# Moving the weights' scale of a quantized projection into its activations, with two products for each tile in place of three

**Trace summary.** How to read it: one execution, slowest core, us unless ns; L and a number is a source line. 1 busy time by engine, 2 the same in 40 slices (tenths; PEclk the granted TensorE clock), 3 DMA queues, 4 the chain that set the end, 5 groups by cost and what they waited for, 6 DMA issues and landing times. The chain is left out here.

```text
span 1354.9 us, 22262 instructions
## 1 busy us (share of the span) xinstructions
PE 1191.6 (88%) x6711; PEld 884.5 (65%) x6712; DVE 728.6 (54%) x1462; ACT 715.1 (53%) x1394; POOL 391.0 (29%) x365
## 2 busy tenths in 40 slices
PE   3679999354798999999998999999999689999995
PEld 2543333121346778878886777777777489999995
DVE  2423545789785776433342234243333578777772
ACT  2234444385787864543452434455344377777773
POOL 2200000378321226000001133212343245555554
PEclk9999999668898999999998999999999789999998
DMA  6000000100001033223204001101134985555543
GB/s 210 1 0 1 0 0 1 62 1 0 0 0 63 18 107 125 63 85 101 62 0 86 1 32 48 44 14 37 47 110 124 262 271 82 89 86 87 86 67 39
DMA packets 79345, 85.07 MB, mean 63 GB/s; under 512 B 15405, under 2 KB 72229, under 8 KB 79141
## 3 DMA queue, kind: packets, MB, share of 16 engines
q1 hardware_dynamic: 56610, 52.08, 13.6%
q0 software_dynamic: 16608, 27.08, 10.4%
q10 hardware_dynamic: 6050, 4.99, 1.2%
HBM read 52.79 MB, written 31.33 MB: 62 GB/s over the span
## 5 line engine op out<-in xcount | busy, mean ns | idle before, releaser
L1901 POOL DMA_INDIRECT out<-eo,zw x78 | 131.6, 1688 | 117.2 <-DMA out<-eo,zw 98.7
L74 PE MATMUL ex_h<-zxH,w1c 128*128 128x256 f32 x624 | 123.9, 292 | 4.0 <-DVE w1c L2018 2.5
L1497 PE MATMUL l_e<-w2F,h3a 128*64 128x256 f32 x1024 | 115.8, 382 | 1.5 <-issue 1.5
L74 PE MATMUL ex_o<-ewHL,exH 128*128 x624 | 114.0, 283 | 0.0
L74 PEld LDWEIGHTS ex_h<-zxH,w1c 128*128 128x128 f32 x624 | 101.7, 195 | 5.8 <-DVE w1c L2018 4.0
L74 PEld LDWEIGHTS ex_o<-ewHL,exH 128*128 128x128 f32 x624 | 97.5, 192 | 0.0
L1497 PEld LDWEIGHTS l_e<-w2F,h3a 128*64 128x64 f32 x1024 | 71.9, 137 | 38.7 <-issue 3.4
L1116 ACT ACTIVATE h2H__4129<-l_h,biases 128x512 fp32r<-128x512 f32 x64 | 44.1, 690 | 100.2 <-PE l_h L74 95.2
L416 PE MATMUL l_h<-Y,cnw 128*128 128x512 f32 x192 | 89.2, 608 | 4.1 <-PEq L303 4.1
L1814 POOL COPY w2F<-we 128x512 f32 x64 | 38.8, 621 | 179.9 <-PE l_e L1497 166.5
L74 PE MATMUL ex_h<-zxL,w1c 128*128 128x256 f32 x312 | 89.2, 286 | 0.0
(11 more groups left out here) (324 smaller groups left out, 3125.1 us busy)
## 6 DMA issues: line engine op xcount, KB each, us to landing
cw<-in_c_w SPq DMA_DIRECT2D x64, 256.0 KB, 3.0
zr<-z_rows SPq DMA_DIRECT2D x78, 129.0 KB, 2.1
z_rows<-pad SPq DMA_DIRECT2D x32, 258.0 KB, 5.7
ew<-in_ew POOLq DMA_DIRECT2D x12, 512.0 KB, 9.8
X<-in_xT SPq DMA_DIRECT2D x8, 512.0 KB, 11.3
out<-xt ACTq DMA_DIRECT2D x8, 512.0 KB
cw<-in_c_wT SPq DMA_DIRECT2D x8, 256.0 KB, 7.5
raw_w<-in_f_w SPq DMA_DIRECT2D x2, 1024.0 KB, 7.2
```

Source lines behind the costliest of these rows:

```text
L74: last = nc.tensor.matmul(out, weights[a], data[b], start=start and n == 0, stop=stop and n == len(PARTS) - 1)
L1497: last = nc.tensor.matmul(ps_e[ts(b % 2, SEQ), q % 2, 0:D], m.h3a[:, k, ts(b, SEQ)], w2[q % 2][:, k, columns(b)], start=k == 0, stop=k == ...
L1901: pool.indirect_dma_start(out, bass.IndirectOffsetOnAxis(ap=m.zw[:, t // 2 % KEPT, t % 2, 1:2].bitcast(I32), axis=0), m.eo[:, t % RING], N ...
```

**Starting point.**

- median of 3 runs: 1357.28 us (1356.71 to 1359.1)
- the profiled execution: 1356.71 us, span 1354.9 us
- mean granted TensorE clock: 0.950 of full speed
- busy: TensorE, VectorE, ScalarE, GpSimd: 88%, 54%, 53%, 29%
- the output projection in the trace: 408 us to 512 us

**Reference program.**

```python
def quantize_w8_per(w, axis):
    amax = jnp.clip(jnp.max(jnp.abs(w), axis=axis, keepdims=True), 1e-08, None)
    scale = 127.0 / amax
    w_q = jnp.clip(jnp.round(w * scale), -128.0, 127.0) / scale
    ...
def quantize_a16(x):
    amax = jnp.clip(jnp.max(jnp.abs(x)), 1e-08, None)
    scale = 32767.0 / amax
    x_q = jnp.clip(jnp.round(x * scale), -32768.0, 32767.0) / scale
    ...
W_in_sim = quantize_w8_per(W_in, axis=0)
W_out_sim = quantize_w8_per(W_out, axis=1)      # one scale for each of the 1024 hidden units
x_sim = quantize_a16(x)
hidden = jax.nn.gelu(x_sim @ W_in_sim + b_in, approximate=False)
hidden_sim = quantize_a16(hidden)
out = hidden_sim @ W_out_sim + b_out
```

**Modification.**

`w_out` now holds the weights as whole numbers of at most 8 bits, in one fp32r tensor; the low part, its subtraction on GpSimd, and the multiplication of the weights by their inverse scale on ScalarE are gone. The inverse scale is a number for each hidden unit, so it is applied to the activations: VectorE's `scaled` takes the rounding constant off and multiplies by it, for every tile. ScalarE then only casts to `gH`. The low part `gL` is a plain subtraction, written by GpSimd for tiles 0, 1, 3, 5 and 7 of a chunk and by VectorE for 2, 4 and 6. TensorE multiplies one weight by `gH` and by `gL`: four matmuls a tile, 32 a chunk. GpSimd's additions to `X` are put between its subtractions, the `release` of the first layer's semaphores moves from the quantization to the block before it, and the two buffers of `o1` lie side by side.

```diff
-    place(nc, m, "w_outH", [P, KF1, D], F32R, w + 4 * KB)
-    place(nc, m, "w_outL", [P, KF1, D], F32R, W + 163 * KB)
+    place(nc, m, "w_out", [P, KF1, D], F32R, w + 4 * KB)
...
             act.wait_ge(sem.wout_m, 1)
-            nc.scalar.activation(m.st2[:], m.st2[:], ACT.Identity, bias=m.nmagic[:]).then_inc(sem.wout_q, 1)
-            body(5, 5)
+            nc.scalar.activation(m.w_out[:], m.st2[:], ACT.Identity, bias=m.nmagic[:]).then_inc(sem.wout_q, 1)
+            segments(act, [5, NC], body)
             act.wait_ge(sem.wout_q, 1)
-            act.wait_ge(sem.w1_dve, 6)
-            for j in range(KF1):
-                last = nc.scalar.activation(m.st2[:, j], m.st2[:, j], ACT.Copy, scale=s1[:, WOUT_A][:, j:j + 1])
-            last.then_inc(sem.wout_q, 1)
-            body(6, 6)
-            act.wait_ge(sem.wout_q, 2)
-            nc.scalar.copy(m.w_outH[:], m.st2[:]).then_inc(sem.wout_q, 1)
-            body(7, 7)
-            act.wait_ge(sem.wout_q, 3)
...
         @block.gpsimd
         def _(pool):
-            pool.tensor_tensor(m.w_outL[:], m.st2[:], m.w_outH[:].bitcast(F32), ALU.subtract).then_inc(sem.wout_low, 1)
-            pool.wait_ge(sem.wout_low, 1)
+            release(nc, sem, L0_SEMS + ["x_loaded"])
...
             segments(pool, [0, NC], body)
-            release(nc, sem, L0_SEMS + ["x_loaded"])
...
+    POOL_LOWS, DVE_LOWS = (0, 1, 3, 5, 7), (2, 4, 6)
+
+    def low1(eng, t, k, used, done):
+
+        eng.wait_ge(sem.g_high, t + 1)
+        if used:
+            eng.wait_ge(sem.g_mm1, t - GS + 1)
+        t = apart(eng, t)
+        eng.tensor_tensor(m.gL[:, k % GS], m.hid[:, t], m.gH[:, k % GS].bitcast(F32), ALU.subtract).then_inc(done, 1)
...
-                    pe.wait_ge(sem.g_low, t + 1)
+                    if k in POOL_LOWS:
+                        pe.wait_ge(sem.g_low_pool, c * len(POOL_LOWS) + POOL_LOWS.index(k) + 1)
+                    else:
+                        pe.wait_ge(sem.g_low, c * len(DVE_LOWS) + DVE_LOWS.index(k) + 1)
                     for h in range(KD):
-                        last = products(nc, ps_o1[:, c % 2, h], [w[:, k, ts(h, P)] for w in w_out],
-                                        (m.gH[:, k % GS], m.gL[:, k % GS]), k == 0, k == KF1 - 1)
+                        for n, g in enumerate((m.gH, m.gL)):
+                            last = nc.tensor.matmul(ps_o1[:, c % 2, h], m.w_out[:, k, ts(h, P)], g[:, k % GS],
+                                                    start=k == 0 and n == 0, stop=k == KF1 - 1 and n == 1)
...
-                    if k % 2:
-                        act.wait_ge(sem.g_round_odd, c * (KF1 // 2) + k // 2 + 1)
-                    else:
-                        act.wait_ge(sem.g_round, c * (KF1 // 2) + k // 2 + 1)
+                    act.wait_ge(sem.g_scaled, t + 1)
                     t = apart(act, t)
-                    nc.scalar.activation(m.gH[:, k % GS], m.hid[:, t], ACT.Identity, bias=m.nmagic[:]).then_inc(sem.g_high, 1)
+                    nc.scalar.activation(m.gH[:, k % GS], m.hid[:, t], ACT.Identity).then_inc(sem.g_high, 1)
...
+            def scaled(c, k):
+                t = c * KF1 + k
+                if k % 2:
+                    dve.wait_ge(sem.g_round_odd, c * (KF1 // 2) + k // 2 + 1)
+                else:
+                    dve.wait_ge(sem.g_round, c * (KF1 // 2) + k // 2 + 1)
+                nc.vector.tensor_scalar(m.hid[:, t], m.hid[:, t], MAGIC, s1[:, WOUT_A][:, k:k + 1], ALU.subtract, ALU.mult)\
+                  .then_inc(sem.g_scaled, 1)
+
             def output(c, rep):
                 for k in range(KF1):
                     t = c * KF1 + k
+
                     if k % 2 == 1 and (rep < NC - 1 or k + 2 < KF1):
                         odd(c + (k + 2) // KF1, (k + 2) % KF1)
-                    dve.wait_ge(sem.g_high, t + 1)
-                    if rep >= 1 or k >= GS:
-                        dve.wait_ge(sem.g_mm1, t - GS + 1)
-                    t = apart(dve, t)
-                    nc.vector.scalar_tensor_tensor(m.gL[:, k % GS], m.hid[:, t], MAGIC, m.gH[:, k % GS].bitcast(F32),
-                                                   ALU.subtract, ALU.subtract).then_inc(sem.g_low, 1)
+                    scaled(c, k)
+                    if k - 1 in DVE_LOWS:
+                        low1(dve, t - 1, k - 1, rep >= 1 or k - 1 >= GS, sem.g_low)
...
-            for c in range(NC):
-                result(c, c)
+            def output(c, rep):
+                for k in POOL_LOWS:
+                    low1(pool, c * KF1 + k, k, rep >= 1 or k >= GS, sem.g_low_pool)
+                    if rep >= 1 and k == 3:
+                        result(c - 1, rep - 1)
+            segments(pool, [0, 1, NC], output)
+            result(NC - 1, NC - 1)
```

More of the change, by code:

```diff
@@ L959, in output_and_layer2 @@
     place(nc, m, "gL", [P, GS, CH], F32R, W + 149 * KB)
[L960 to L963, removed]
+    place(nc, m, "o1", [P, 2, KD, CH], F32, W + 159 * KB)
     w1, w2 = (m.f2w1H, m.f2w1L), (m.f2w2H, m.f2w2L)
@@ L1073, in result @@
                         act.wait_ge(sem.x2_sum, 2 * c - 3 + h)
-                    nc.scalar.activation(o1[rep % 2][:, h], ps_o1[:, c % 2, h], ACT.Identity, bias=bias(m, "b_out", h),
+                    nc.scalar.activation(m.o1[:, c % 2, h], ps_o1[:, c % 2, h], ACT.Identity, bias=bias(m, "b_out", h),
                                          scale=s1[:, ISH]).then_inc(sem.o1_act, 1)
@@ L1107, in body @@
             def body(c, rep):
-                if rep == 0:
-                    act.wait_ge(sem.x2_sum, 2 * (NC - 1))
                 for j in range(KF1):
@@ L1215, in result @@
                     x = m.X[:, h, ds(at, CH)]
-                    pool.tensor_tensor(x, x, o1[rep % 2][:, h], ALU.add).then_inc(sem.x2_sum, 1)
-            for c in range(NC):
-                result(c, c)
+                    pool.tensor_tensor(x, x, m.o1[:, c % 2, h], ALU.add).then_inc(sem.x2_sum, 1)
+            def output(c, rep):
[5 more added lines that the diff above has]
+            result(NC - 1, NC - 1)
             pool.wait_ge(sem.w2_low, 2)
@@ L2075 @@
 L1_SEMS = """raw_loaded du_c_pool w1_loaded l1_const lap du_a lap_mm win_q win_t win_m win_mm du_u us_edge du_d du_c w1_scale wout_m
-wout_q wout_low w1_dve w1_rec us_mid du_b du_done du_max q_done hid_act hid_mm q_int q_high q_dve hid_max g_round g_mm1
-x2_sum o1_act g_high g_low g_round_odd""".split()
+wout_q w1_dve w1_rec us_mid du_b du_done du_max q_done hid_act hid_mm q_int q_high q_dve hid_max g_round g_mm1
+x2_sum o1_act g_scaled g_high g_low g_low_pool g_round_odd""".split()
 L2_SEMS = """tok2_mm xs_copied tok2_act y2_added turn2_mm y2_low h2a_act h2a_mm w2_low x3_sum h2a_low o2_mm
```

**Effect.** Run time went up by 1.5%.

| | before | changed |
|---|---|---|
| median of 4 runs each | 1358.19 us | 1378.26 us |
| ratio, 95% interval | | 1.0153 [1.0125, 1.0182] |
| the profiled execution, its span | 1356.71, 1354.9 us | 1381.73, 1380.0 us |
| busy: TensorE, VectorE, ScalarE, GpSimd | 88%, 54%, 53%, 29% | 86%, 55%, 51%, 32% |

The account below looks back on a forecast made before the run. It took TensorE as the projection's limit before the change, and GpSimd and VectorE disturbing each other after it. Plus 9 us over eight chunks, plus about 1, less 2 to 3, gave about +7 us: 1364 us, between 1345 and 1384.

Parts of the forecast that it names:

- the forecast's own mechanism: Output projection: work added to VectorE and GpSimd, which disturb each other, makes a chunk 1.1 us longer, 9 us over eight.
- the offer: Output projection: dropping 16 of 48 matmuls frees up to 1.8 us a chunk, 14 us over eight; ScalarE needs 9.1 us.
- GpSimd needs 8.7 to 9.4 us a chunk: Output projection: two additions of together 3.08 us and five subtractions of 1.12 us or more each, even undisturbed.
- I take 12: Output projection: a chunk assumed at 12 us, 1.1 us more than now, between 9.4 and about 14 us.
- the longer way to the first tile: Start of the output projection: the first tile comes later, adding about 1 us.
- no exclusion: Output projection: VectorE's twelve operations do not exclude GpSimd at all, so a chunk takes 9.4 us.
- full exclusion: Output projection: VectorE's twelve operations (4.8 us) exclude GpSimd wholly, so a chunk takes about 14 us.
- The removed wide subtraction: Before the quantization: without GpSimd's wide subtraction, for which a tiny VectorE multiply waited, 2 to 3 us come back.
- The other side: Output projection: good GpSimd and VectorE overlap, a chunk at 9.5 us, 1344 us in all; chance of faster 0.35.

**Why the prediction was right, and where its sizes were off.**

**The outcome and its main cause.** The forecast was slower, 1364 us with a range of 1345 to 1384; measured was 1378.26 us, 20.1 us more than before. The direction came true by the forecast's own mechanism, but the forecast change was +7 us, about a third of the measured one, and it was the wide range that held the result. The cause lies in the output projection, where a chunk of 512 tokens takes 13.96 us in place of 10.88. The change took 16 of 48 matmuls from TensorE, which was the limit, and put seven GpSimd operations (9.8 us) and twelve VectorE operations of scalar form into each chunk. VectorE's operation takes 0.47 us alone and about 1.5 us where GpSimd is at work; GpSimd in turn waits along the chain of data, for the high part that ScalarE can write only when VectorE has scaled the tile. With the same arithmetic in a form that takes one operand from PSUM the twelve operations took 0.68 and 0.74 us each, never more than 0.75, and although slower by themselves they brought the chunk to 12.73 us, or 11.21 us where TensorE's clock stayed full, and the kernel to 1366.9 us. With ScalarE's eviction moved two tiles later as well, the chunk took 10.8 us, GpSimd's work unchanged. The later eviction alone left it at 13.5 to 14.6 us. With all eight subtractions on VectorE, five operations more for it, the chunk took 12.07 us and the kernel 1364.61 us, as GpSimd then held VectorE up only in its additions.

**TensorE is the limit and the offer is up to 1.8 us a chunk: held as an offer.** With GpSimd's subtractions cut to 32 of 512 columns, and so taken almost off the exclusion, a chunk took 10.25 us with the same order, 0.6 us under the kernel before. The full offer, a chunk of 9.1 us, was never reached. ScalarE, forecast at 9.1 us of work a chunk, had 8.7.

**GpSimd needs 8.7 to 9.4 us a chunk: a little low.** It needed 9.8 us, as a subtraction took 1.27 to 1.44 us and not a quarter of the wide one, 1.12 us.

**"I take 12" us a chunk between 9.4 (no exclusion) and 14 (full exclusion): this step failed.** It was 13.96 us, full exclusion. A row of the trace before pointed to this: the tiny multiply beside GpSimd's wide subtraction ended at 338.11 + 2.14 = 340.25 us, where the subtraction ended at 335.72 + 4.50 = 340.22, so it waited until the other engine's whole instruction was over. Taking the middle had no ground in a row. The step was worth 1.1 us a chunk in the forecast and was 3.1 us in the first chunks. By the last chunk's additions the changed kernel was 20.7 us late. Of this 0.4 us was there when the projection began and 0.9 us is the longer way to the first tile, so the chunks lost 19.4 us where the forecast had 9. These 10 us are most of the miss of 14. Pairs 5, 6 and 7 of the additions, with the splitting of weights in between, fell back by a further 4.8, 1.5 and 5.0 us, and pair 8 gained 2.2; what sets those was not looked into.

The Trainium skill, "SBUF — State Buffer", section "Who interferes with whom", says that a VectorE instruction in a two-port mode contends with GpSimd, and that whoever issues first holds the shared pair for the whole instruction while the other "fully blocks". The traces agree for VectorE's side: 1.48 to 1.56 us against 0.47. The same section says that an instruction with at most one SBUF input outside those modes does not contend; here it agrees too, with at most 684 and 748 ns for the operations that had one operand in PSUM. It also counts an instruction with two SBUF inputs as contending with GpSimd's reads; the subtraction on VectorE, 0.69 us alone, took 1.75 us beside GpSimd's additions.

**The longer way to the first tile, about 1 us: held.** From the projection's first operation to its first matmul it took 412.82 - 408.32 = 4.5 us, before 411.52 - 407.91 = 3.6 us.

**The removed wide subtraction gives back 2 to 3 us: failed, as something took its place.** The multiply that had waited for it fell from 2.14 to 0.23 us, but the release of semaphores, moved into the same short block, kept VectorE idle for 2.27 us ahead of the quantization. The stretch took 4.87 us against 5.04 us before. With the release put back to its old place it took 3.13 us, so even by itself the removed subtraction gives 1.9 us. The forecast put the moved release at nothing. Together with a reduction that began 0.8 us later in this trace, the projection began 0.4 us late and not 2 to 3 us early, which is the other 3 us of the miss.

**The other side, 1344 us if the two engines overlap well: its condition did not hold.** With it nearly made true, by short subtractions, the kernel took 1350.5 us in one run.

**What the prediction did not speak of.** Relieved of a third of its work, TensorE sat idle 4.2 us a chunk, and its granted clock fell from 1.00 to 0.88 on average over a chunk: after a gap of 2.4 us a few matmuls ran 0.23 us apart, and then eight of the 32 ran 0.43 us apart, at the lower of the two levels, 1.2 GHz. In three chunks of the changed kernel no engine is seen waiting for TensorE, so the lower clock costs nothing visible there. In the kernel with one operand in PSUM it delayed the chunk's last matmul and so the eviction that GpSimd waited for: two chunks at 0.87 took 12.7 us, the next, at 1.00, took 11.21 us.

**What to carry to other kernels.**

When work is moved from the engine that is the limit to VectorE and GpSimd, add the durations of the kinds that exclude each other and don't take their maximum: here 4.8 and 9.8 us gave 14 us a chunk, near their sum. A row in which a short VectorE operation ends exactly with a GpSimd operation is reason to price the exclusion in full. An operation with one operand in SBUF and the other in PSUM can be slower alone and yet faster beside GpSimd, and once the exclusion is gone something else sets the pace, here TensorE's clock and the place of the eviction. In a short block, count what the change puts in as well as what it takes out.

**What the runs showed of the hardware that was not expected.**

- VectorE's scalar operation over 512 float32 columns in two sweeps with a step of two elements took 482 ns, the same as contiguous, and was held up by GpSimd just as much (1526 ns). The Trainium skill, "VectorE: DVE Perf Modes", section "What auto-detection actually checks", names for the two-port mode that source and destination be in SBUF with outermost dimensions both even or equal; a step of one it names for the mode that wants 16-bit types. The 482 ns agree.
- VectorE's `scalar_tensor_tensor` with one operand in PSUM took 673 to 684 ns 48 times over, beside a GpSimd that was busy 9.64 us of a chunk of 12.73.
- The release of the first layer's semaphores on GpSimd cost about 1.7 us in a block with nothing else to wait for (4.87 against 3.13 us).
- TensorE's clock over the same 32 matmuls of one loop was 0.87, 0.87 and 1.00 of full speed in three chunks that follow each other.
